# Removing every filler matmul of TensorE from a four-layer transformer tower

## The edit

The helper, its counts and all of its calls are taken out. Nothing else is changed: no real instruction, wait, buffer or order.

```diff
--- before.py
+++ after.py
@@ -51,7 +51,6 @@
 QK_ORDER = (0, 2, 1, 3)
 LOADS = 16 * 6
 
-BUSY_FRONT, BUSY_LOAD, BUSY_SPREAD, BUSY_TAIL, BUSY_NORM, BUSY_SCALE = 20, 18, 8, 4, 47, 28
 LN_EPS = 1e-5
 
 NEG = -1e30
@@ -137,14 +136,6 @@
 
         self.mark(ins)
         self.settle()
-
-
-def keep_busy(k, c, s, bank, n):
-
-
-    for _ in range(n):
-        k.nc.tensor.matmul(s.ps[:, bank, :], c.identb[:, :], c.identb[:, None, :].to_broadcast([P, TPB, P]),
-                           start=True, stop=True)
 
 
 def copy_rows(ap, n):
@@ -989,9 +980,6 @@
                     rows(x, t, j)
 
             SPARE = 7
-            if front is None and ahead is None:
-
-                keep_busy(k, c, s, SPARE, BUSY_FRONT)
             x_transposes(0, 0)
             x_transposes(0, 1)
             if ahead is None:
@@ -1042,18 +1030,13 @@
                         qk(1, m)
                     if sparse:
                         key_row(1)
-                if B == 1:
-
-                    keep_busy(k, c, s, SPARE, BUSY_LOAD)
                 for rho in range(LEAD):
                     for j in range(GH):
                         rows_ahead(0, rho - LEAD, j)
 
-                        keep_busy(k, c, s, SPARE, 1)
                     if rho == TPB:
                         maxima_to_rows(Step(0))
 
-            keep_busy(k, c, s, SPARE, BUSY_SPREAD)
             for n in range(CORE_STEPS):
                 before, x_, after = step(n - 1), Step(n), step(n + 1)
                 pe.wait_ge(s["rp"], n + 1)
@@ -1079,15 +1062,9 @@
             values(end, TPB - 1)
 
             left = col_bank(col["att", B - 1, 1] + 1)
-            keep_busy(k, c, s, left, BUSY_TAIL)
             back_to_tokens(end)
-            keep_busy(k, c, s, left, BUSY_TAIL)
             last_transposes(1)
-            keep_busy(k, c, s, left, BUSY_TAIL)
             last_output(1)
-            if fronted or then is not None:
-
-                keep_busy(k, c, s, left, BUSY_NORM if fronted else BUSY_SCALE)
 
         @s.block.vector
         def _(dve):
@@ -2224,7 +2201,6 @@
                                                   xf[b][:, i * T:(i + 1) * T], start=i == 0, stop=i == CT - 1)
                         mm.then_inc(s["gu"], 1)
 
-                    keep_busy(k, c, s, 7, 12)
                     turn(0)
                     for b in range(B):
                         pe.wait_ge(s["xf"], 2 * b + 2)
@@ -2237,7 +2213,6 @@
 
                     pe.wait_ge(s["ev"], 2 * HALF)
                     pe.wait_ge(s["o"], NW - 4)
-                    keep_busy(k, c, s, 7, 10)
 
 
 
@@ -2304,7 +2279,6 @@
                 @s.block.tensor
                 def _(pe):
 
-                    keep_busy(k, c, s, 7, 8)
                     for b in range(OWN):
                         for j in range(TPB):
                             t = b * TPB + j
@@ -2628,9 +2602,6 @@
 
             def turn_queries(b):
 
-                if b + 1 == B:
-
-                    keep_busy(k, c, s, 1, 10)
                 pe.wait_ge(s["red"], GROUPS * (b + 1))
                 if b:
                     pe.wait_ge(s["md"], 8 * b)
@@ -2638,9 +2609,6 @@
                     last = nc.tensor.transpose(s.ps[:, 2, j * P:(j + 1) * P],
                                                qkv[b % 2][:, j * 3 * HD:j * 3 * HD + 2 * HD], c.ident[:, :])
                 last.then_inc(s["qk"], 1)
-                if b + 1 == B:
-
-                    keep_busy(k, c, s, 1, 5)
 
             def scores(b, j):
                 W = (j + 1) * P
@@ -2655,9 +2623,6 @@
             def turn_weights(b, j):
 
                 n = TPB * b + j
-                if b + 1 == B:
-
-                    keep_busy(k, c, s, 5, 3)
                 pe.wait_ge(s["ex"], n + 1)
                 if j == 0 and b + 1 < B:
                     pe.wait_ge(s["lg"], b + 1)
@@ -3304,7 +3269,6 @@
                                               st[:, b * G4 + kt * C:b * G4 + (kt + 1) * C], start=kt == 0, stop=kt == TPB - 1)
                     mm.then_inc(s["o"], 1)
 
-                keep_busy(k, c, s, 7, 34)
 
             @s.block.scalar
             def _(act):
@@ -3556,7 +3520,6 @@
                     pe.wait_ge(s["xf"], i + 1)
                     if (i, u) == (0, 1):
 
-                        keep_busy(k, c, s, 7, 4)
                         pe.wait_ge(s["xf"], 2)
                     elif i:
                         pe.wait_ge(s["mu"], 2 * i + u - 1)
@@ -3607,23 +3570,17 @@
                         turn_x(i + 2)
 
                 pe.wait_ge(s["mu"], 2 * NP - 1)
-                keep_busy(k, c, s, 4, 4)
                 turn_hidden(NP - 2, 0)
 
-                keep_busy(k, c, s, 4, 7)
                 turn_hidden(NP - 2, 1)
                 down(NP - 2, 0)
                 pe.wait_ge(s["mu"], 2 * NP)
                 down(NP - 2, 1)
                 turn_hidden(NP - 1, 0)
-                keep_busy(k, c, s, 4, 2)
                 down(NP - 1, 0)
-                keep_busy(k, c, s, 4, 4)
                 turn_hidden(NP - 1, 1)
-                keep_busy(k, c, s, 4, 4)
                 down(NP - 1, 1)
 
-                keep_busy(k, c, s, 4, 28)
 
 
 
@@ -3734,7 +3691,6 @@
                 mm.then_inc(s["mm"], 1)
 
 
-            keep_busy(k, c, s, 0, 8)
             pe.wait_ge(s["own"], 1)
             for b in range(CHUNKS):
                 turn_context(b)
@@ -3914,7 +3870,6 @@
                         pe.wait_ge(s["xf"], 2 * (b - 1) + i + 1)
                     turn_chunk(k, c, s.ps[:, i, 0:TC], xs[:, b * (TPC * C):(b + 1) * (TPC * C)], i, TPC).then_inc(s["tr"], 1)
 
-            keep_busy(k, c, s, 5, 12)
             turn(0)
             for b in range(CHUNKS):
                 pe.wait_ge(s["xf"], 2 * b + 2)

```

## The computation

```python
h = _L0_tok_ref(x, ...)                       # einsum('bhid,oi,od->bho')
h = h + _L0_attn_ref(_layernorm(h), ...)      # 16 heads, top 64 keys of each query
h = h + _L0_ffn_ref(_layernorm(h), ...)       # gated, 4-bit weights, 16-bit activations,
                                              # scales from the maximum over the whole tensor
h = h + _L1_attn_ref(_layernorm(h), ...)      # 16 heads, dense, layer norm behind
h = h + _L1_ffn_ref(_layernorm(h), ...)       # mixture of attention experts, causal
h = h + _L2_attn_ref(_layernorm(h), ...)      # "spin" attention, tanh
h = h + _L2_ffn_ref(_layernorm(h), ...)       # gated, fp4 quantised
h = h + _L3_attn_ref(_layernorm(h), ...)      # causal attention, 8 inertial steps, GELU layer
h = h + _L3_ffn_ref(_layernorm(h), ...)       # 4 // 16 = 0 tokens routed: its layer norm is left
```

## The kernel as it stood

| | |
|---|---|
| time, median of 3 runs | 971.38 us (970.86 to 1039.18) |
| profiled execution: own time | 971.8 us |
| profiled execution: span of its slowest core (core 6) | 970.0 us (cores: 963.9 to 970.0) |
| granted TensorE clock, mean of that core | 0.959 |
| PE busy | 833.1 us (86%), 4328 matmuls |
| DVE / ACT / POOL busy | 673.3 / 422.4 / 60.7 us |
| HBM traffic | 61 GB/s over the span |

### One profiled run, no edit

The page is one execution under the profiler, slowest core; times in us unless marked ns, Lnnn a source line. Parts: engine busy times, 40 slices in busy tenths (PEclk is TensorE's granted clock), DMA queues, the critical chain, the costliest instruction groups (busy, mean ns, idle before and its releaser), DMA issues. The chain is left out here.

```text
span 970.0 us, 12543 instructions; the slowest of 8 cores (963.9 to 970.0 us)
## 1 busy us (share of the span) xinstructions
PE 833.1 (86%) x4328; PEld 461.1 (48%) x4357; DVE 673.3 (69%) x1615; ACT 422.4 (44%) x728; POOL 60.7 (6%) x134
## 2 busy tenths in 40 slices
PE   8996899999989799899906889998998998888786
PEld 6882444445445345444404432343465555444465
DVE  1676788797897976796987589177533578476483
ACT  0234345545545354236984527710114412537434
POOL 1000001001001010000000102020000000013100
PEclk9997899999999899999958989999999999999999
DMA  8823532431413101000001382040000040280000
GB/s 240 255 80 75 127 83 44 104 60 34 131 33 67 50 17 49 1 33 16 0 0 34 102 210 102 1 129 2 1 1 1 1 66 1 72 205 28 1 1 11
DMA packets 39329, 59.85 MB, mean 62 GB/s; under 512 B 5595, under 2 KB 28897, under 8 KB 38882
## 3 DMA queue, kind: packets, MB, share of 16 engines
q1 hardware_dynamic: 39266, 59.04, 23.8%
HBM read 46.97 MB, written 12.06 MB: 61 GB/s over the span
## 5 line engine op out<-in xcount | busy, mean ns | idle before, releaser
L1668 ACT ACTIVATE a_pt<-a_ps 128x512 f32<-128x512 f32 (+1 forms) x284 | 149.7, 574 | 139.0 <-PE a_ps L915 85.2
L897 PE MATMUL a_ps<-a_ks_,a_qs 96*128 96x512 bf16 (+3 forms) x384 | 121.4, 326 | 24.7 <-DMA a_ks_<-a_scratch 8.8
L912 PE MATMUL a_ps<-a_qs,a_ks_ 128*128 128x512 bf16 (+3 forms) x359 | 108.7, 313 | 4.1 <-ACT a_pt L1668 1.4
L1267 DVE CUSTOM_DVE_ANT_0 a_ps<-a_ps,a_maskb 128x256 f32<-128x256 f32 (+2 forms) x192 | 103.1, 580 | 7.0 <-PE a_ps L897 5.8
L1272 DVE TENSOR_REDUCE a_nmf<-a_ps 128x1 f32<-128x512 f32 (+3 forms) x108 | 65.9, 663 | 23.4 <-PE a_ps L900 13.6
L933 PE MATMUL a_ps<-a_pt,a_vsb 128*32 128x512 f32 (+3 forms) x768 | 77.2, 474 | 5.1 <-POOL a_pt L1721 2.5
L915 PE MATMUL a_ps<-a_maskt,identb 128*128 128x512 bf16 (+3 forms) x256 | 76.7, 302 | 1.6 <-ACT a_maskt L1558 0.7
L912 PEld LDWEIGHTS a_ps<-a_qs,a_ks_ 128*128 128x128 bf16 x384 | 37.1, 98 | 80.5 <-ACT a_pt L1668 33.1
L146 PE MATMUL a_ps<-identb 128*128 128x512 bf16 x239 | 64.6, 391 | 0.8 <-PEq L104 0.8
L897 PEld LDWEIGHTS a_ps<-a_ks_,a_qs 96*128 96x128 bf16 x384 | 38.0, 100 | 57.3 <-DMA a_ks_<-a_scratch 10.4
L804 PE MATMUL a_ps<-a_xfb,a_wqk 128*128 128x512 f32 x96 | 48.9, 649 | 6.6 <-ACT a_xfb L1540 5.3
(11 more groups left out here) (517 smaller groups left out, 1582.4 us busy)
## 6 DMA issues: line engine op xcount, KB each, us to landing
a_qs<-a_scratch SPq DMA_DIRECT2D x24, 192.0 KB, 3.6
a_ks_<-a_scratch SPq DMA_DIRECT2D x24, 192.0 KB, 4.1
a_scratch<-a_hib SPq DMA_DIRECT2D x24, 128.0 KB
a_scratch<-a_midb SPq DMA_DIRECT2D x24, 128.0 KB
a_scratch<-a_lob SPq DMA_DIRECT2D x24, 128.0 KB
a_qs<-a_scratch SPq DMA_DIRECT2D x24, 128.0 KB, 4.3
a_ks_<-a_scratch SPq DMA_DIRECT2D x24, 128.0 KB, 4.5
m_wq<-in_m_wqkv SPq DMA_DIRECT2D x1, 3072.0 KB
```

What stands on the lines that cost most here:

```text
L897: mm = nc.tensor.matmul(s.ps[:, bank, o:o + W], qs[x.g][0:R, j * T + t * P:j * T + (t + 1) * P], ks[x.g][0:R, j * T:j * T + W], start=True ...
L912: mm = nc.tensor.matmul(s.ps[:, bank, o:o + W], ks[x.g][:, j * T + kt * P:j * T + (kt + 1) * P], qs[x.g][:, j * T + q0:(j + 1) * T], start ...
L1267: one = nc.vector.tensor_tensor_reduce(scores, scores, m, 1.0, -3e38, ALU.add, ALU.max, nm[x.par][:, first + jj:first + jj + 1])
L1668: nc.scalar.activation(to, copy_rows(s.ps[:, bank, 0:heads * (T - q0)], T - q0), ACT.Exp).then_inc(s["ex"], 1)
```

## Forecast, written ahead of the run

Nothing was taken as throughput-bound where the change acts: TensorE waits at seams between stages, and fillers hold its clock up. 971.4 us plus 26 for cold re-entries minus 3 given back made 994.4, say 995 us, range 979 to 1014.

## On the chip

The kernel now needs 1.6% more time.

Without the fillers the kernel takes 988.1 us against 970.63 us (medians of 10 runs each on the same chip), 17.5 us more. One run of the kernel before, at 1039.18 us, was in a slower state of the chip; the ratio of the fast runs alone is 1.0164, 95% interval 1.0136 to 1.0192, so slower, and inside 2%. A correction to the count given for the kernel before: it issues 403 fillers, which is what its trace holds, with 129 of them in `a1` and 62 in `a3` (the one behind each row product comes 24 times in each, not 32).

A forecast was written before the change was run, and what follows sets the result against it.

The forecast's parts named there:

- the mechanism: At seams between stages: a filler has no consumer, frees only what waits behind it in TensorE's queue, and holds up the clock.
- The largest chance, 0.62: Whole kernel slower by over 2%; within 2% had 0.36 and faster by over 2% had 0.02.
- the sum: Whole kernel: 971.4 us before, plus 26 for cold re-entries, minus 3 given back, 994.4, say 995 us.
- The price of one re-entry: After a wait: 5 us at half clock plus 1.2 to 1.5 us, so 3.1 us lost where PE sets the pace.
- 14 places at 60%: Seams from f0u to i_f: all would cost 43 us; some already cold or beside busy DVE, so +26 us.
- What comes back: Fillers in front of real work, 14.39 us in 550 to 575, mostly under DMA and DVE waits: 3 us in all.
- The case against it: Load stretches, tails and seams: fillers delay ready work, real work keeps most clocks up; 19 us met by 12, 978 us.
- Six cold places: In the case for ending not slower: real work keeps the clock up in most seams, leaving 6 cold re-entries, 19 us.
- 12 us given back: In the case for ending not slower: filler taken from the queue ahead of ready work in load stretches and tails.

## Review

### Why the prediction was right in direction and range, and off in two terms

**Main cause.** Without fillers TensorE's granted clock falls to its half level (1.2 GHz) while PE waits where one stage hands to the next, and in the chains of short waits at the end of the mixture and of the causal attention; the matmuls behind the wait, for which everything else waits, run on it. VectorE has the same 1615 instructions in both kernels; by how far each starts later without fillers, the kernel loses 0.7 to 4.1 us at ten such places, 23 us in all. It gains 6 us over the first scores of the sparse attention (1.9) and the first maxima of the dense and the causal one (1.5 and 2.5); at the first of these and the last, fillers had stood in front of ready work. With the fillers between stages put back alone, the loss of 16.2 us on a core's span was down to 1.1 +- 2.4 us; with all fillers in place but one column wide, it was +15.6 +- 2.1 us, at a mean granted clock of 0.894. So it is the clock, not the order or the queue. At the last of the ten places PE reads so, before and then after (start, length, work, idle before):

```profile
942.49 2.75 PE L146 MATMUL i_f_ps<-identb 128*128 128x512 bf16 x12 [0.78 <-PEq L104]
945.18 0.44 PE L2382 MATMUL i_f_ps<-ident,i_xs 128*128 128x128 f32 x2
946.41 3.91 PE L3926 MATMUL i_f_ps<-i_f_xfb,i_w 128*128 128x128 f32 x32 [0.79 <-ACT i_f_xfb L3958]
```

```profile
958.54 0.48 PE L2356 MATMUL i_f_ps<-ident,i_xs 128*128 128x128 f32 x2 [3.47 <-DVE i_xs L3626]
959.76 6.62 PE L3881 MATMUL i_f_ps<-i_f_xfb,i_w 128*128 128x128 f32 x32 [0.74 <-ACT i_f_xfb L3913]
```

The wait for the same VectorE result is there in both; before, 2.75 us of it were filled. Behind it the same 32 products take 3.91 us at 2.4 GHz and 6.62 us at 1.2 GHz. The granted clock of the stretch, third number from the right, reads 1.00 before and 0.50 after:

```profile
945.00:950.00 5.00, 4.21 (x35) 3.79 (x34) 1.88 (x7) 4.23 (x11) 0.00 (x0) 1.00 0.00 0
960.00:965.00 5.00, 5.00 (x24) 5.00 (x25) 1.24 (x4) 3.03 (x6) 0.00 (x0) 0.50 0.00 0
```

**The time.** Forecast were 995 us and a range of 979 to 1014; measured 988.1 us. The direction and the mechanism (a filler has no consumer, what it holds up is the clock) were right. The largest chance, 0.62, was given to slower by over 2%, and the ratio came out at 1.0164 (1.0136 to 1.0192): that chance was too high because the sum was too high by a third, 23.6 us for 17.5. Both terms that were mis-sized (told below) lay some 3 us to the same side.

**The price of one re-entry.** Coming back from a wait with the clock down was put at 3.1 us where PE sets the pace. At the head of the last stage it measured 6.62 - 3.91 = 2.7 us, at the head of the quantised layer 2.5 us, at the head of the dense attention 3.0 us by the lag. This term was about right for a stage head.

**How many, and what share of them pays: the term that was mis-sized.** The sum took 14 places at 60%, 26 us. The trace has ten that pay, at 2.3 us on average: 23 us by the lag of VectorE's starts, and 20.4 +- 1.5 us by the run that kept the fillers of the load stretches alone. Nine of the ten were among the 14; the end of the sparse attention (0.9 us) was not. The other five of the 14 show no loss above 0.3 us. Two of them are ends of a stage whose next head was counted as well: the end of the dense attention and that of the fp4 layer, where the fillers ahead of the last 28 were worth nothing (0.0 us at the head of the causal attention with them out and the 28 kept). One is the start of the inertial steps. The last two wait for loads; in the dense attention VectorE sets the pace there, busy for 5.00 of 5 us (570 to 575 us) while PE is at half clock.

**What comes back: mis-sized too.** The sum gave back 3 us for fillers that stand in front of real work. Taking those of the load stretches out of the kernel before made it faster by 4.0 +- 1.8 us. About half of that was one place that the forecast did not name: 8 fillers at full clock between two ready matmuls ahead of the first scores of the sparse attention, 1.89 us in the trace; without these alone the kernel is 2.3 +- 1.0 us faster. The rest lies in the load stretch of the causal attention; the 50 fillers in that of the dense attention cost nothing that the traces show: with all fillers of the load stretches out and the others kept, the 1.5 us gained over its first maxima are lost again soon after (1.9 us).

**The case against it** was that few seams need the fillers and that what they take from the queue comes near to what they give, 19 us against 12. Six cold places were too few, ten paid; and 12 us given back were too many, it was 4.0 us by the run and 6 us by the lag.

**Time at the half clock and what it costs.** From the mean granted clocks, the slowest core spent 2 x (1 - 0.891) x 986.1 = 215 us at the half level after and 2 x (1 - 0.959) x 970.0 = 80 us before. In the Trainium skill, the page "TensorE: Matmul & The Clock Gate" (section Terms) gives the penalty as the throttled time multiplied by 1 - K/N, here by one half. An estimate by that rule is 68 us for the 135 us between them, a kernel of about 1039 us; the runs contradict it with 17.5 us. PE was idle in some 55 us of the added time. What it does besides fillers is busy for 59 us more, of which 17.5 us reach the end; the rest must have lain beside waits for other engines and for loads. Here the rule gives an upper bound.

The same page of the Trainium skill (Part 1, What's actually happening) calls the ramp penalty "<1% of a typical kernel span". Here the re-entries that 295 fillers prevent cost 20.4 us of 970, or 2.1%: this kernel has many short stages and pays at ten places.

### What to carry to other kernels

Fillers pay where two things meet: PE waits long enough for its clock to fall, and the first matmuls behind the wait have no other engine beside them as slow as they are. Put them ahead of the wait that the next stage has anyway, one block for each seam; put none in front of matmuls that are ready (eight of them cost 2 us in this kernel), and none in a stretch paced by VectorE or by loads (50 of them gained nothing in the dense attention, and all 108 of the load stretches cost 4 us). To find which is which, line up the starts of an engine that has the same instructions in both traces, and read where the lag steps. Then test the steps by runs, as the clock can also come back at another moment without any change of fillers (1.6 us in one execution).

### What the runs showed of the hardware

On both chips of the experiments pairs of cores were held at a third level of granted clock. With the fillers one column wide, cores 0 and 1 of one die had 0.849 and 0.848, and cores 2 and 3 of the same die 0.894 and 0.894:

```profile
core 0: 1011.6 us, clock 0.849
core 1: 1009.8 us, clock 0.848
core 2: 983.6 us, clock 0.894
core 3: 980.2 us, clock 0.894
```

On core 0 of that execution a stretch of 5 us in which PE is busy throughout reads

```profile
700.00:705.00 5.00, 5.00 (x11) 2.18 (x10) 2.44 (x2) 0.00 (x0) 0.00 (x0) 0.81 0.00 0
```

and the records behind it name 0.812 as a level of its own, held for 3 to 58 us at a time on this core. In the Trainium skill, "TensorE: Matmul & The Clock Gate" (Seeing it yourself, the note on a peak-current limiter) names a state of 13/16, 0.81, for the whole die once a third core runs dense matmuls. The level agrees; that it takes the whole die does not agree with these rows, where two cores of four have it and two have not.

The fillers may bring that level on. Core spans without it were 150 of 256 in the three experiments that left out most of the fillers between stages or made them one column wide, and 122 of 424 in the kernel before and the three that kept them. On such a chip the gain from fillers is then smaller for the whole kernel: with them one column wide it took 1004.67 us against 999.57 us (medians of 10 and 19; ratio 1.0005, 0.9841 to 1.0168), where undisturbed spans differ by 15.6 us. That the fillers are the cause is not shown; no run was made for it.

With 403 fillers one column wide the mean granted clock of undisturbed cores was 0.894, against 0.891 to 0.896 with none and 0.957 to 0.961 with 512 columns each. Twelve narrow ones were done in 0.44 us and twelve wide ones in 2.75 us, so width and busy time changed together; a row of narrow ones long enough to fill the wait was not run.
